# TensorE's program of the expert stage: a loop of four turns, or 64 groups written out

**Profile.** One profiled execution on the slowest core, in us unless ns is written; L12 is line 12 of the kernel. 1 busy time (PEld: TensorE's weight loads), 2 busy tenths in 40 slices (PEclk: granted clock), 3 DMA queues, 4 the chain that ended last, 5 costly groups with the idle time before them and its releaser, 6 DMA issues. The chain is left out here.

```text
span 3909.4 us, 83803 instructions
## 1 busy us (share of the span) xinstructions
PE 3529.1 (90%) x28672; PEld 2260.5 (58%) x28672; DVE 2686.7 (69%) x5563; ACT 2122.6 (54%) x3488; POOL 1726.4 (44%) x1395
## 2 busy tenths in 40 slices
PE   2799999999999999999999983299999999999997
PEld 1466766667666666666666762155555555555554
DVE  3787877878778777787777866865555555655654
ACT  1555555555555555555555552266656666665664
POOL 1234233343333433324333220156666766666666
PEclk9799999999999999999999986599999999999999
DMA  7422323223232232332322205323333332323233
GB/s 131 62 42 46 54 50 52 42 46 54 47 51 46 46 54 44 51 49 46 54 43 49 39 17 141 121 38 68 50 64 49 69 69 46 67 47 66 47 49 45
DMA packets 297487, 219.80 MB, mean 56 GB/s; under 512 B 107846, under 2 KB 284680, under 8 KB 297208
## 3 DMA queue, kind: packets, MB, share of 16 engines
q1 hardware_dynamic: 188562, 155.40, 20.9%
q0 software_dynamic: 107264, 62.29, 10.1%
q10 hardware_dynamic: 1496, 0.01, 0.0%
HBM read 115.76 MB, written 62.74 MB: 46 GB/s over the span
## 5 line engine op out<-in xcount | busy, mean ns | idle before, releaser
L1937 POOL DMA_INDIRECT out_dram<-contrib,idx_cur x256 | 600.0, 2344 | 341.4 <-DVE contrib L1789 230.1
L1760 DVE SCALAR_TENSOR_TENSOR hTs<-hTe,scales,hTs 128x456 f16<-128x456 f32 x514 | 322.5, 686 | 462.8 <-ACT hTs L1235 462.8
L1540 DVE TENSOR_TENSOR pr<-pr,bias_t 114x684 f32<-114x684 f32 x512 | 481.5, 965 | 85.0 <-ACT pr L1094 85.0
L962 PE MATMUL SC<-xgT,ws 128*128 128x456 f16 x2316 | 469.2, 357 | 0.4 <-issue 0.4
L1094 ACT ACTIVATE pr<-SC 114x684 f32<-114x684 f32 x512 | 374.6, 747 | 145.1 <-PE SC L484 145.1
L403 PE MATMUL G<-img,w1t 128*128 128x392 f32 x768 | 344.2, 539 | 73.5 <-DMA img<-turned 56.9
L1881 POOL CAST qkp<-qkraw 114x256 f16<-114x256 f32 x128 | 90.4, 730 | 721.9 <-DVE qkraw L1471 721.9
L1930 POOL DMA_INDIRECT xg<-xn_rows,idx_cur x264 | 306.9, 1163 | 116.7 <-issue 60.3
L962 PEld LDWEIGHTS SC<-xgT,ws 128*128 128x128 f16 x2316 | 227.2, 98 | 221.5 <-issue 3.8
L545 PE MATMUL SC<-yT,w1m 128*128 128x456 f16 x1536 | 321.8, 356 | 18.0 <-DVE yT L1441 17.4
L1235 ACT ACTIVATE hTs<-hTe,scales 128x456 f16<-128x456 f32 x514 | 330.9, 670 | 0.0
(11 more groups left out here) (280 smaller groups left out, 7088.7 us busy)
## 6 DMA issues: line engine op xcount, KB each, us to landing
raw<-in_x_dram SPq DMA_DIRECT2D x192, 196.0 KB, 6.3
img<-turned SPq DMA_DIRECT2D x384, 98.0 KB, 2.8
we<-in_L_ffn_W_dram SPq DMA_DIRECT2D x34, 1024.0 KB, 7.7
out_dram<-stage SPq DMA_DIRECT2D x32, 456.0 KB
xn_rows<-stage SPq DMA_DIRECT2D x32, 456.0 KB
xg<-xn_rows,idx_cur POOLq DMA_INDIRECT x264, 3.6
out_dram<-contrib,idx_cur POOLq DMA_INDIRECT x256, 5.5
bias_by_distance<-pr SPq DMA_DIRECT2D x1, 2429.6 KB, 29.5
```

Source lines behind the costliest of these rows:

```text
L962: last = pe.matmul(RING[bank2(key)][:, 0:W], ws1[eb][:, wp, c, m * 128:(m + 1) * 128], xgT[:, xp, c, :], start=c == 0 and i == 0, stop=c = ...
L1540: dve.tensor_tensor(pr[g % 4][:, :, :], pr[g % 4][:, :, :], bias_t[:, 2 * pair:2 * pair + 2, :], ALU.mult).then_inc(probs_done, 1)
L1760: dve.scalar_tensor_tensor(hTs[:, 1, m, :], hTe[:, m, :], scale_at(scales, 2, e), hTs[:, 0, m, :], ALU.mult, ALU.subtract).then_inc(h_spli ...
L1937: pool.indirect_dma_start(out=out_rows, out_offset=bass.IndirectOffsetOnAxis(ap=idx_cur[k4][:, t:t + 1], axis=0), in_=contrib[k][:, t, :], ...
```

**Old kernel.**

| what | value |
|---|---|
| median of 3 runs | 3908.82 us (3907.87 to 3909.85) |
| profiled execution: its own time / its span | 3911.18 us / 3909.4 us |
| TensorE matmul busy, whole span | 3529.1 us (90%) |
| VectorE / ScalarE / GpSimd busy | 2686.7 (69%) / 2122.6 (54%) / 1726.4 us (44%) |
| granted TensorE clock, mean | 0.965 |
| instruction queues q8 and q14 | 91 packets, 1.49 MB; 74 packets, 0.61 MB |

**Reference program.**

```python
h = _L0_tok_ref(x, ...)                       # patches -> 196 or fewer tokens an image, two matmuls
h = jnp.concatenate([h, txt], axis=1)
h = h + _L0_attn_ref(_layernorm(h), ...)      # 16 heads, relative bias, causal mask, MLP 256-1024-256
h = h + _L0_ffn_ref(_layernorm(h), ...)

def _L0_ffn_ref(x, Wr, W1, b1, W2, b2):       # E = 8 experts, D = 256, hidden 1024
    ...
    scores = jax.nn.softmax(xt @ Wr, axis=-1)
    G, idx = jax.lax.top_k(scores.T, k)       # k tokens of each expert
    X_in = xt[idx]
    h = jax.nn.gelu(jnp.einsum('ekd,edh->ekh', X_in, W1) + b1[:, None, :], approximate=False)
    X_e = jnp.einsum('ekh,ehd->ekd', h, W2) + b2[:, None, :]
    contrib = (G[..., None] * X_e).reshape(E * k, D)
    out = jnp.zeros((N, D), dtype=x.dtype).at[idx.reshape(-1)].add(contrib)
    return out.reshape(B, S, D)
```

**Patch.** TensorE's hardware loop over pairs of experts is replaced by a Python loop, so that the program text holds all 64 groups one after the other. The order of its operations, the tiles and the semaphores are the same; what was a value computed from the loop's register (the counts that waits compare with) is now a constant. The loops of ScalarE, VectorE and GpSimd are not touched.

```diff
             for m in range(AHEAD):
                 w1_block(0, -1, m, free=False)
-            with eng.Fori(0, NE // 2) as E:
-                for eb in range(2):
-                    e = E * 2 + eb
-                    for p in range(GROUPS):
-                        group(e, eb, p)
+            for e in range(NE):
+                for p in range(GROUPS):
+                    group(e, e % 2, p)
```

**Predicted.** TensorE was taken to set the expert stage's time. Removing its returns gains 18.1 us (13.6 + 3 x 1.5), 5 us come back through VectorE and ScalarE, a gain of 13 us: 3895.5 us, range 3889 to 3903 us.

**After the run.** The kernel needs nearly the same time, 0.25% less.

The kernel with TensorE's program written out takes 3898.28 us (median of 10 runs, 3895.26 to 3901.75) where the kernel before takes 3908.10 us (10 runs, 3904.84 to 3911.82): ratio 0.9975, 95% interval 0.9965 to 0.9985. That is faster by 0.25%, 9.8 us, inside the range of the prediction.

The account below looks back on a forecast made before the run.

Parts of the forecast that it names:

- What went: TensorE's three returns to its loop head: stops of 13.6 us plus 3 x 1.5 us, 18.1 us, all on the path.
- the slow matmuls behind them: Twelve matmuls behind a TensorE stop, 4.00 us against 2.31 us in mid-turn; counted as 1.5 us for each return.
- The reading that the clock had fallen: At the twelve matmuls behind a stop: their slowness was read as the clock having fallen in the stop.
- What came back: At three turn ends, VectorE's and ScalarE's returns hold TensorE some 1.6 us each, 5 us in all.
- the 1.84 us read for VectorE: VectorE's own return to its loop head, priced at 1.84 us, until then beside TensorE's stop.
- neither engine has much slack: VectorE and ScalarE at the turn ends: TensorE's weight load already waits 0.27 us for VectorE's low parts a group earlier.
- The case that ScalarE's return costs as much as TensorE's: At the turn ends: little but the slow matmuls is won, 4 to 5 us, time about 3904 us; no separate chance.
- The feared case, gaps in the longer straight text: TensorE's written-out groups: 0.3 us in each of 64 costs 19 us, about 3910 us; chance of slower 0.02.

**Why the prediction was right.**

**The main cause.** Going back to the head of a loop of 16 groups stopped TensorE for 4.4 to 4.7 us at each of three returns, 13.6 us in all, and its clock was at the lower level for most of the matmuls right behind each. With all 64 groups written out there is no return and no stop, and the three groups in which a turn ended went from 81.91 to 67.67 us. That it is the return, and a return over a long text, was shown by runs. With TensorE's loop of four turns made into two loops of two, it stopped at the two returns (5.0 and 5.7 us) and not where the first loop ran on into the second. With eight loops of a single wait added to the written-out program it did not stop at all (1335.5 us from the first turn to the last matmul, against 1335.3). How long a text must be for its return to stop TensorE was not measured.

**What went: predicted 18.1 us, measured 18.9 us.** The stops were read off directly, 13.6 us. For the slow matmuls behind them 4.5 us were put down; the twelve matmuls took 4.00, 3.62 and 4.53 us where 2.31 us is usual, 5.2 us together. The next matmuls behind the third stop were slow too (3558.56 to 3559.86 us at 0.50 of the clock); an estimate from their length and clock is 0.65 us more. The reading that the clock had fallen was right: it was granted at 0.57, 0.63 and 0.50 there and at 1.00 elsewhere from the first turn to the last matmul.

**What came back: predicted 5 us, measured 4.8 us of waits.** The claim was that VectorE and ScalarE still go back, each at about the 1.84 us read for VectorE, that their returns lie beside each other, that neither engine has much slack, and that TensorE would wait some 1.6 us at each turn end. It waits three times, 1.57, 1.77 and 1.51 us, for VectorE's low parts, so the path was right. That the size came out so close is partly luck. VectorE's return cost it 1.20 to 1.46 us, not 1.84 us, and TensorE's waits were 0.3 us longer than that each time. ScalarE's price, which could not be seen beforehand, was 2.8 to 3.4 us, and ScalarE did have slack: with VectorE's loop written out and ScalarE's kept, the groups at the turn ends were only 1.4 to 1.6 us longer than the median. VectorE had none: with ScalarE's loop written out and VectorE's kept, TensorE waited 1.8 to 2.1 us behind stops of VectorE of 1.7 to 2.0 us. With the loops of both written out the groups at the turn ends shrank to 20.66 us, like any other. The case that ScalarE's return costs as much as TensorE's, with a time of 3904 us, did not come.

**The feared case, gaps in the longer straight text, did not come.** The median group stayed at 20.74 us, with constants in TensorE's waits as with registers, so the constants gained nothing on TensorE. What the returns brought was extra instruction traffic. These are the instruction queue q8's packets inside the three stops of the kernel before, and then those of its attention loop from 200 to 2200 us (packets, MB, share of 16 engines):

```profile
q8 instruction: 1, 0.02, 1.6%
...
q8 instruction: 1, 0.02, 1.7%
...
q8 instruction: 1, 0.02, 1.8%
...
q8 instruction: 4, 0.07, 0.0%
```

One packet falls into each stop (in the first at 2874.14 us, 1.20 us long, in a stop from 2872.38 to 2877.01 us), and another within 0.7 us behind its end, where a group of straight text has about one in 20 us. In the kernel after, no packet of q8 starts between 2863 and 2882 us. So TensorE's stop holds a fetch of instructions; what fills the rest of the 4.6 us does not show. With one return less and the same instructions (83,804 against 83,803), q8 carried 89 packets in place of 91. The 82 of the written-out kernel can't be set against these to price a return, since it also executes 689 instructions fewer.

The Trainium skill, on the page "Runtime: NRT & Kernel Launch", section "Instruction fetch mechanics", says that instructions are fetched ahead in sequence in blocks of 16 KiB, and that a taken branch to a target outside the part held has to wait for a fetch. The trace agrees where it can show it: 1.49 MB in 91 packets is 16.4 KB each, straight text ran without a stop, long returns stopped with a fetch inside the stop, and short ones did not stop. The section gives the part held in two ways, as room for 2048 instructions on TensorE and as a window of two blocks. By the first, an estimate for one turn here, 16 groups of 128 matmuls with as many weight loads, is 4096 instructions, which do not fit, and for one turn of the attention loop (632 matmuls in its 70 us) 1264, which do; by the second, neither would fit. The trace speaks for the first: at the 29 returns of the attention loop TensorE stops for 0.18 us at most, and the 4 packets above are all that q8 brings in 2000 us of it.

**The size of the whole.** Predicted were 13 us; the expert stage became shorter by 14.2 us in the traces, the medians differ by 9.8 us (interval 5.9 to 13.7 us, from the ratio's). The traced execution of the kernel before was 3.1 us above its median and that of the kernel after 2.8 us below, so part of the 14.2 us may be the choice of executions. What makes executions of one kernel differ remains open; the stage doesn't always begin at the same moment: its first row transposes start between 2531.4 and 2540.3 us over seven traces whose program up to there is the same, though for these two kernels only 1.2 us apart.

**What to carry to other kernels.**

Look for idle time with no releaser at the first instruction of a loop turn, and add the slow matmuls behind it: here the second was 5.2 us on top of 13.6. Before counting all of it as a gain, look at the same place for the stops of engines that loop as well, since the longest of them takes over; here writing out one more loop left most or all of the delay, and only both took it away (the kernel then stood at 3883.9 us against 3905.6 us before). A short loop needs no such care: the returns of a loop of one wait showed no stop, and those of the attention loop, 632 matmuls a turn, 0.18 us at most. The limit between that and a turn of 16 groups was not looked for.

**What the hardware showed that was not expected.**

- A long return has no fixed price on TensorE. The stops were 4.4 to 4.7 us with one loop of four turns and 5.0 and 5.7 us with two loops of two, in one trace each; ScalarE's were 2.8 to 3.4 us and VectorE's 1.2 to 2.1 us at the same places.
- Taking out one return of three brought nothing that could be measured (ratio 1.000, 0.9988 to 1.0012). In its one trace, of its slowest execution, the two returns left were dearer: 28.52 and 29.33 us for their groups against 26.76 to 28.04 us.
- With ScalarE's loop written out and VectorE's kept, TensorE's first wait was 2.14 us, and the eighteen matmuls behind it took 5.21 us (to 2892.99 us) where 3.61 us stand behind waits of 1.57 us; the granted clock was down to 0.60 in their second half. Behind the wait of 1.79 us at the next turn end, in the same kernel, eighteen took 3.61 us, and in the kernel with two loops they took 3.61 us behind a wait of 2.05 us too.
